# Two attentions in one decoder layer: the order of scores, spread and evacuation in the third step

**Trace summary.** The page is one execution under the profiler, slowest core; times in us unless marked ns, Lnnn a source line. Parts: engine busy times, 40 slices in busy tenths (PEclk is TensorE's granted clock), DMA queues, the critical chain, the costliest instruction groups (busy, mean ns, idle before and its releaser), DMA issues.

```text
span 189.9 us, 3394 instructions
## 1 busy us (share of the span) xinstructions
PE 161.8 (85%) x1127; PEld 111.6 (59%) x1127; DVE 131.3 (69%) x313; ACT 111.3 (59%) x193; POOL 76.4 (40%) x131
## 2 busy tenths in 40 slices
PE   0395898999999769689999899989698999999940
PEld 0184575665566436576645566668466778777830
DVE  0558789888543486789875774366749797787885
ACT  2624465468887255461766779624758788878600
POOL 7322144555342103034052455111019866567533
PEclk9999699999999999999978999999999999999996
DMA  5996010000000000000000033000006445432201
GB/s 169 322 310 216 0 29 7 10 10 19 9 3 0 0 3 0 0 16 16 5 16 10 14 116 110 3 0 0 3 3 192 118 133 165 119 103 55 60 2 55
DMA packets 11268, 11.51 MB, mean 61 GB/s; under 512 B 930, under 2 KB 8044, under 8 KB 11252
## 3 DMA queue, kind: packets, MB, share of 16 engines
q1 hardware_dynamic: 9744, 9.57, 17.4%
q10 hardware_dynamic: 1508, 1.73, 2.8%
HBM read 10.34 MB, written 0.28 MB: 56 GB/s over the span
## 4 chain that ended last, share of the span: by engine, by line
PE 51%; DVE 13%; ACT 13%; POOL 9%; issue 9%; DMA 2%; POOLq 0%; DVEq 0%; ACTq 0%
PE SA L1198 7%; PE OT L1252 6%; PE PM L1121 5%; PE ST L1230 5%; ACT pt L541 4%; POOL wlo L413 3%; ACT qk L552 3%; DMA x<-x_dram 2%; POOL kres L493 2%; POOL rstd L366 2%; PE ST L1518 2%; PE SA L1129 2%; PE PM L1206 2%; PE ST L1520 1%; PE ST L1519 1%
## 5 line engine op out<-in xcount | busy, mean ns | idle before, releaser
L800 DVE TENSOR_REDUCE mx<-SA 128x2 f32<-128x512 f32 (+1 forms) x64 | 39.8, 656 | 12.6 <-PE SA L1198 11.9
L541 ACT ACTIVATE pt<-ST 128x1024 f32<-128x1024 f32 x32 | 32.7, 1027 | 3.8 <-PE ST L1230 3.7
L1041 DVE TENSOR_TENSOR hlo<-ST,hhi 128x512 fp32r<-128x512 f32 x32 | 21.8, 691 | 7.0 <-ACT ST L733 5.0
L1198 PE MATMUL SA<-kz,qk 128*128 128x512 f32 (+1 forms) x56 | 23.3, 466 | 0.0
L733 ACT ACTIVATE ST<-ST,colp 128x512 f32<-128x512 f32 x32 | 20.1, 655 | 0.6 <-PE ST L1520 0.6
L411 POOL TENSOR_TENSOR wlo<-wraw,whi 128x512 fp32r<-128x512 f32 x8 | 10.3, 1289 | 21.5 <-ACT whi L628 21.5
L1252 PE MATMUL OT<-pt,vp 128*32 128x256 f32 x256 | 18.0, 400 | 0.0
L437 POOL CAST kz<-qk 24x256 fp32r<-24x256 f32 x28 | 11.1, 396 | 15.8 <-DVE qk L923 7.5
L1518 PE MATMUL ST<-xhi,whi 128*128 128x512 f32 (+1 forms) x36 | 14.3, 398 | 3.2 <-DVE hlo L1041 1.6
L732 ACT ACTIVATE hhi<-ST,colp 128x512 fp32r<-128x512 f32 x16 | 11.0, 688 | 7.2 <-PE SA L1529 7.2
L1121 PE MATMUL PM<-masks,identb 128*128 128x256 bf16 x96 | 14.6, 286 | 0.0
(11 more groups left out here) (283 smaller groups left out, 382.2 us busy)
## 6 DMA issues: line engine op xcount, KB each, us to landing
wraw<-w_dram SPq DMA_DIRECT2D x16, 256.0 KB, 3.0
qres<-scr_comb SPq DMA_DIRECT2D x8, 256.0 KB, 3.2
xm<-xmask_dram SPq DMA_DIRECT2D x1, 1024.0 KB, 7.2
kz<-qk SPq DMA_DIRECT2D x28, 24.0 KB
cst<-const_dram SPq DMA_DIRECT2D x1, 520.0 KB, 7.4
cx<-ctx_in_dram ACTq DMA_DIRECT2D x1, 512.0 KB, 9.6
rw<-rows_dram ACTq DMA_DIRECT2D x1, 460.0 KB, 8.7
cst<-const_dram ACTq DMA_DIRECT2D x1, 384.0 KB, 7.5
```

The source lines that it names most:

```text
L541: act.activation(pt[:, i % 2, 2 * p:2 * p + 2, :, :].rearrange("p j k q -> p (j k q)"), ST[:, p, :], ACT.Exp, scale=1.0 if a == 1 else flo ...
L800: dve.tensor_reduce(at[:, n, :] if i == 0 else at[:, 2 * pair:2 * pair + 2, q], SA[:, n % 2, :].rearrange("p (j k) -> p j k", j=2)[:, :, 0 ...
L1041: dve.tensor_tensor(hlo[:, fb, :], hidden_bank(fb), hhi[:, fb, :].bitcast(F32), ALU.subtract).then_inc(sem("hlo"), 1)
L1198: last = mm(SA[:, n % 2, :].rearrange("p (j k) -> p j k", j=2)[:, :, 0:keys], qk[:, b, g, 0, q * P:(q + 1) * P], kz[:, i % NKZ, 2 * pair:2 ...
```

**Starting point.**

| what | value |
|---|---|
| time, median of 3 runs | 190.76 us (190.22 to 191.49) |
| the profiled execution | 191.6 us, span 189.9 us |
| TensorE matmuls busy | 161.8 us (85% of the span) |
| VectorE busy | 131.3 us (69%) |
| ScalarE busy | 111.3 us (59%) |
| GpSimd busy | 76.4 us (40%) |
| values of group 0 in attention 1, in attention 2 | start at 39.01 us and at 98.03 us |
| evacuations to qk on ScalarE, both attentions (L552) | 12, of 0.69 us |
| exponentials of both attentions (L541) | 32, 1.03 us each |

**Task.**

```python
# attention 1 (queries and keys rotated, keys normalised, causal for the last 64 tokens)
lsim = jnp.einsum('bid,bjd->bij', q_lat, lkv)
attn = jax.nn.softmax(jnp.where(mask, neg, lsim), axis=-1)
out = jnp.einsum('bij,bjd->bid', attn, lkv)
...
# attention 2, in the expert block
scores = jnp.einsum('bqhd,bkhd->bhqk', q, k) / math.sqrt(dh)
attn = jax.nn.softmax(scores, axis=-1)
out = jnp.einsum('bhqk,bkhd->bqhd', attn, v).reshape(b, s, d)
return out @ Wo + bo
```

**Change tried.** After the values of group 0, the step i = 2 of the loop is written out in another order, in both attentions, and the loops begin at 3. On TensorE the first half of the transposed scores of group 2 now stands ahead of two scores of group 4, and its second half ahead of the spread of group 2 of batch 1. On ScalarE both exponentials of group 2 now stand ahead of the evacuation of that spread, and the copy `live_queries` of group 3 stands behind it. VectorE and GpSimd keep their order, and nothing is computed that was not before.

```diff
@@ ScalarE, attention(a)
                 live_queries(a, 2)
                 exponentials(a, 1, 1)
                 out_rows(a, 0)
-                for i in range(2, NG):
+                exponentials(a, 2, 0)
+                exponentials(a, 2, 1)
+                spread_out(a, 1, 2)
+                live_queries(a, 3)
+                out_rows(a, 1)
+                for i in range(3, NG):
                     if i < GH:
                         spread_out(a, 1, i)
                     elif a == 1 and i < GH + B:
@@ TensorE, attention(a)
                 pe.wait_ge(sem(spread_sem(a, 1, 1)), spread_count(a, 1, 1))
                 values(0, 0)
                 values(0, 1)
-                for i in range(2, NG - 2):
+                scores_T(2, 0)
+                scores(4, 0)
+                scores(4, 1)
+                scores_T(2, 1)
+                pe.wait_ge(sem(f"ots{a}"), 1)
+                spread(a, 1, 2)
+                max_T(3)
+                scores(4, 2)
+                scores(4, 3)
+                pe.wait_ge(sem(spread_sem(a, 1, 2)), spread_count(a, 1, 2))
+                values(1, 0)
+                values(1, 1)
+                for i in range(3, NG - 2):
                     scores(i + 2, 0)
                     scores(i + 2, 1)
                     pe.wait_ge(sem(f"ots{a}"), i - 1)
```

**Predicted.** The prediction took the loop through ScalarE and bank OT, without later slack, as the bound: delays of 0.35 and 0.2 us, 0.55 us on 190.76, less what next steps catch up, gave 191.2 us, range 190.0 to 192.4.

**Outcome.** Run time went up by 1.5%.

The changed kernel took 192.88 us (median of 4 runs, 192.12 to 194.00), the kernel before 190.49 us beside it (188.94 to 191.49): the ratio is 1.015, 95% interval 1.0097 to 1.0204. The profiled execution took 193.52 us, its span is 191.8 us.

What follows compares the result with a forecast made beforehand.

Steps and rivals of the forecast that it cites:

- The delay of the order: Changed step of both attentions: OT's evacuation behind two exponentials delays the next spread, 0.35 us in attention 1, 0.2 in attention 2.
- 0.2 us at half pace: Attention 2, where TensorE works at half pace: the next spread, at 104.87 before, comes 0.2 us later.
- what later steps catch up: Steps after the changed one: a deduction from the 0.55 us total delay on 190.76, giving 191.2 us.
- Its sum for the next spread in attention 1: Values start at 43.25, take 1.07 us, copy 0.4 us: spread put at 44.85 instead of 44.51, 0.35 us lost.
- The cost of the split on TensorE: Changed step: splitting the transposed scores takes TensorE some 0.4 us more, which falls into the wait for the evacuation.
- The new wait of 0.7 us: TensorE before the values: the wait lowers its clock for another 2 us, near 192.7 us; slower by over 1%: chance 0.09.
- The step that failed: the clock: TensorE's clock: no change counted in the 191.2 us; a further 2 us at lower clock only the strongest way to more.
- a fall in the new step: TensorE's clock down another 2 us before the values, near 192.7 us; slower by over 1% had chance 0.09.

**Why the prediction was wrong.**

**What the slowdown is made of.** Over all runs the changed kernel takes 193.34 us on average (18 runs) and the kernel before 191.00 us (80 runs): 2.34 us. TensorE spends 14.0 us of a run at the lower of its two clock levels (1.2 GHz) instead of 9.6 us. At 0.34 us lost for each us there, the 4.4 us more (95% interval 1.6 to 7.2) are worth 1.5 us. The rest, 0.85 us (0.53 to 1.17), is the order itself; the traces of the two changed steps at full clock show 0.28 and 0.35 us of it. So by the means the lower clock is the larger part of the measured outcome and the new order the smaller part, though the first is known no better than 0.5 to 2.4 us.

**The delay of the order: right in size in attention 1, low in attention 2.** The prediction said that with both exponentials ahead of it the evacuation of OT would begin 1.1 us later (42.5 instead of 41.39 us), the values of group 1 0.5 us later, and the next spread 0.35 us later. With the new order in attention 1 alone, in a run that stood 0.13 us ahead at the values of group 0, the evacuation began at 42.33, the values at 43.06 instead of 42.74, and the outputs were copied 4.18 us after those of group 0 instead of 3.90: 0.28 us lost. In attention 2 the prediction had 0.2 us at half pace; it is 0.24 us between the two profiles that both have half pace there (first to last copy of outputs 22.80 instead of 22.56 us), but 0.35 us at full clock. The prediction took off about 0.1 us for what later steps catch up; in attention 1 nothing was, as the 0.28 us was still there, to 0.01 us, at each following copy. Its sum for the next spread in attention 1 is also 0.13 us short as written (43.25, 1.07 and 0.4 make 44.72, not 44.85).

**The cost of the split on TensorE: right in size, wrong in place.** The prediction gave 0.4 us for issuing the transposed scores in two halves and let them fall into the wait for the evacuation. With attention 1 alone changed, the split cost TensorE 0.37 us (from the values of group 0 to the last scores ahead of the next values 3.65 us instead of 3.28), but there was no wait to take it up: the scores ended at 43.05 and the evacuation at 43.01, and the values began at 43.06. The new wait of 0.7 us that the prediction feared measured 0.01 us on the matmuls and 0.33 us on the weight load, which had stood idle for 0.25 us there before. So in attention 1 both paths, ScalarE's with two exponentials and TensorE's with the split, are equally long, and by these rows moving the evacuation forward alone would have won back next to nothing (no run tried it). In attention 2 at full clock ScalarE's path is the longer one: TensorE's matmuls wait 0.22 us for the evacuation. That both halves of the change feed the delay is seen with each alone: ScalarE's new order alone put the two copies 5.02 us apart, TensorE's alone 4.51 us, both together 4.18, neither 3.90.

Why the split costs time is to be seen in one row of the trace after, where a later group has both halves behind one another:

```profile
49.67 0.51 PE L1235 MATMUL ST<-qm,qk 26*128 26x256 f32 x8
```

Eight matmuls take 0.51 us, as four do: the halves use different rows of the array and run at the same time. In the Trainium skill, the page "TensorE: Matmul & The Clock Gate", section "Part 3: Packing small matmuls — row/col tiling", says that matmuls on tiles with different rows run concurrently; the trace agrees. In the changed step of the old order the eight matmuls and the four of the spread lay side by side within 0.98 us (40.62 to 41.60). With full-width scores between the halves, each half takes its own 0.50 us.

**The step that failed: the clock.** The prediction took the clock as it stands in one profile before, put its change at nothing in the sum, and named a fall in the new step as an unlikely way to a time near 192.7 us; the time came out at 192.88 us, above its range of 190.0 to 192.4. Two things were wrong in this. First, the kernel before is itself no fixed point: repeated unchanged it took 188.68 to 195.42 us at mean clocks of 0.986 to 0.947. Second, the changed kernel is at the lower clock more often: its mean clock was 0.965 or lower in 12 of 18 runs (8 of 14 without the four that raised the question), the kernel before's in 12 of 80. The term that the sum lacks measures 1.5 us. Nor does it come the way that the prediction gave for it, by a longer wait of TensorE: that wait is all but absent in attention 1, and in the one trace that stays at 1.2 GHz through the changed step there TensorE has work all the time.

**How the new order does it: seen, not settled.** In two profiles a step with the new order that was entered at 1.2 GHz was left at 1.2 GHz too. The changed kernel was there from 37.7 to 47.9 us in attention 1, the copies of outputs 7.27 us apart instead of 4.18, and the kernel with attention 2 alone from 95.0 to 108.8 us. The kernel before, run again and entering the same step at the lower clock in attention 1, had the full clock back after 3.4 us (39.9 to 43.3). In the held step TensorE has thin work, done one after another: between 41.1 and 44.5 us there are 15 matmuls, eight of them on 26 or 32 of the 128 rows, where with the old order the spread and the transposed scores run side by side. But in two other passes with the new order the clock did come back after 3.4 us (37.5 to 40.9 and 98.9 to 102.3 us of the first profile). That makes two held passes of four, against none of four with the old order (near 40 and 101 us in the kernel before run again, near 97 us in its first profile and in the one with attention 1 alone changed), which is too few to tell from chance; and with the old order too a stretch elsewhere lasted 6.8 us. Six idle matmuls in attention 2 and three in attention 1 did not raise the clock (mean 0.960 in 12 runs). So the lower clock goes with the new order over many runs, clearly when both attentions have it. With attention 2 alone it is less sure (12.0 us at 1.2 GHz against 9.6 us with neither, 10 of 23 runs at 0.965 or lower against 12 of 80, but only 5 of the 13 later ones against 6 of 27 beside them); with attention 1 alone it is 10.7 us, within what chance can do (2 of 20 runs). That the thin matmuls hold it down is the likeliest reading, and is only argued. The falls near 37 and 72 us of the changed profile need not come from the change at all, as the kernel before has such ones at 39.9 and 74.0 us in its repeat.

The same page of the Trainium skill, section "What's actually happening", says that the slow clock is the default and that "activity releases the throttle", and that only two levels occur. The traces agree on the levels: granted 0.50 and 1.00 in the stretches above. On the other half they show this: an engine that the trace gives as busy for 3.40 of 3.40 us, several times in a row, stayed at 1.2 GHz.

**What chance added.** The four runs that gave the ratio of 1.015 all had mean clocks of 0.961 to 0.965; fourteen later runs had 0.935 to 0.994. The time of 192.88 us is nevertheless no accident of these four, as the 14 others have a median of 193.73 us. But six of these 14 had mean clocks of 0.969 to 0.994 and took 190.28 to 191.81 us: in runs with few falls the changed kernel lies about where the prediction had it.

**What to carry to other kernels.**

The delay that a new order brings to a loop through several engines can be read from one trace to some 0.1 or 0.15 us: follow the one buffer that all stages share (here the bank OT), and count on every engine, not only on the one that waited before, the instructions that the new order puts ahead of its release. Here TensorE's path came out as long as ScalarE's. The same trace says little about TensorE's clock: repeat the kernel unchanged before a difference of 1% is explained, list mean clock beside time, and compare two orders at equal clock. And when small matmuls on different rows of the array stand next to each other, a full-width matmul put between them makes each of them pay its own pass: 0.50 us at full clock and 0.79 us at the lower one here.

**What was not expected of the hardware.**

- The same program on the same chip took 188.68 to 195.42 us in eleven runs, in step with a mean granted clock of 0.986 to 0.947; each us at 1.2 GHz cost 0.34 us.
- TensorE stayed at 1.2 GHz for 10.2 and for 13.7 us in a row with no idle time in the trace; it had 12 to 24 matmuls per 3.4 us there, against 36 or 37 in a stretch of the same length at full clock.
- Idle matmuls of 0.11 us, three and six of them, put behind the spread of the changed step, did not lift the mean clock (0.960 against 0.964) and cost 0.15 and 0.29 us.
